# Two-layer model on one core: last stage recast in tiles of 128 tokens, and the projection's squares moved from GpSimd to ScalarE

## The chip, the cores and the metric

The kernel runs on one core of a Trainium2 chip. The metric is the device time of one execution, in microseconds (us); lower is better. A core has TensorE (PE, with its weight loads as PEld), VectorE (DVE), ScalarE (ACT), GpSimd (POOL) and SyncE (SP), each with an instruction queue of its own, and DMA engines that all of them share. Engines meet through semaphores only.

## What is computed

Tokens: 8 sequences of 1024, width 256, all float32. Layer 0 is causal attention with a gated mixture of experts; layer 1 is a gated delta rule with another mixture as gate. The parts that the change touches are in layer 1:

```python
xn = _layernorm(x)
q = silu(causal_conv(xn @ Wq));  k = silu(causal_conv(xn @ Wk));  v = silu(causal_conv(xn @ Wv))
q = q / max(sqrt(sum(q * q)), eps);  k = k / max(sqrt(sum(k * k)), eps)   # per head of 128
...
out = delta_rule(q, k, v, alpha, beta) * rms * o_norm_w * silu(xn @ Wg)
s = out @ Wo                                                             # [8192, 512] @ [512, 256]
g = _silu(ffn(xn))
x = x + s * g
```

## The kernel before

`two_layers` (L2163) runs nine stages one after the other. Each stage is a function with its own buffers and semaphores, and a barrier of all engines separates it from the next. Everything between stages goes through DRAM. Each engine's program is written out by hand, so the order in the code is the order in the queue. `this(n, per, k)` and `last(n, per, k)` give the count that a semaphore must have reached in turn n or in the turn before.

Two stages are touched.

**`project_l1`** (buffers `g_`) works on 16 chunks of 512 tokens, two per sequence (s = 0 and 1). A chunk has M = 20 blocks of 128 output channels: m = 0 to 15 are keys and queries (MQK = 16), 16 to 19 are values. For each m:
- PE makes `pP[m % 2]` (L1308: two float32 matmuls, four records of 512 columns in the profile), once ACT has copied block m-2 (`p_copied`).
- ACT copies it to `raw` (L1358) and, times the last tap, to `y` (L1360).
- DVE works in pairs of blocks: three taps for each of the two (L1407, six instructions), the short copies to `tail` (L1410), the maximum (L1414). A pair begins when ACT has copied both its blocks. After the pairs 6, 10, 14 and 18 it also weights a gate tile (L1420). Call one pair's start to the next pair's start a period.
- ACT applies Silu to `z` three blocks later (L1341: in the step for m it does block m-3), and SP stores z.
- POOL squares z into `sq` (L1268), for m below 16.
- PE adds the squares of four blocks up over channels (`sums`, L1281, four matmuls of 32 rows), called at m = 7, 11, 15 and 19. It also makes a gate tile of 512 columns (L1322) at m = 4, 8, 12, 16, the same size of work as one block.

At the end of a chunk PE turns the four value blocks, with ACT's copies in between, and the turned sums; DVE has nothing to do then until the next chunk's first block is copied.

**`finish_l1`** (buffers `i_`), the last stage, works on 16 chunks of 512 tokens: SP loads o (1 MB), x1 and gate (0.5 MB each) into two slots. PE turns all sixteen 128x128 blocks of o (L2126), ACT copies the four rows of them (L2144), PE multiplies four tiles of 128 tokens with Wo (L2132), DVE multiplies each by the gate (L2158) and at the end adds x1 over the whole chunk (L2160). POOL stores the chunk. There is one result buffer `y`: POOL waits for the store to land before it frees `y` (`y_free`, L2110 and L2111), and DVE's first multiplication of a chunk waits for that (L2155). `pY` has two buffers. In PE's queue the turning of chunk n+1 stands behind all four products of chunk n.

Of the kernel before, what the change touches and what calls it, by code (L numbers as in the profile page):

```python
# [7 lines left out]
P = 128  # L8
# [1162 lines left out]
def project_l1(nc, w, xnT_d, kq_d, v_d, silu_gate_d, nsq_d, ab_d):  # L1171
# [8 lines left out]
    with ExitStack() as ctx:  # L1180
# [75 lines left out]

        @block.gpsimd
        def _(pool):
            pool.sem_inc(squared, MQK)
            with pool.Fori(0, B) as b:  # L1260
                for s in range(2):
                    n = b * 2 + s
                    pool.wait_ge(g_made, last(n, T))
                    pool.dma_start(xT[:, s], xt[b, s]).then_inc(x_in[s], 16)
                    for m in range(MQK):
                        pool.wait_ge(z_ready, this(n, M, m + 1))
                        pool.wait_ge(summed, this(n, MQK, (m - 8) // 4 * 4 + 4))
                        pool.tensor_tensor(sq[:, m % 8], z[:, m % 4], z[:, m % 4], ALU.mult).then_inc(squared, 1)  # L1268

        @block.tensor  # L1270
        def _(pe):
# [29 lines left out]
            with pe.Fori(0, B) as b:  # L1301
                for s in range(2):
                    n = b * 2 + s
                    pe.wait_ge(x_in[s], b * 16 + 16)
                    for m in range(M):
                        pe.wait_ge(p_copied, this(n, M, m - 1))
                        for k in range(K2):
                            mm = pe.matmul(pP[:, m % 2], wp[:, k, m, :], xT[:, s, k, :], start=k == 0, stop=k == K2 - 1)  # L1308
                        mm.then_inc(p_made, 1)
                        if m >= 7 and m % 4 == 3:  # L1310
                            sums(pe, n, m - 7)
                        if m == 2:
                            pe.wait_ge(ab_ready, last(n, 1))
                            for t in range(T):
                                for k in range(K2):
                                    mm = pe.matmul(pAB[:, t * 16:(t + 1) * 16], xT[:, s, k, t * P:(t + 1) * P], wab[:, k, :], start=k == 0, stop=k == K2 - 1)
                            mm.then_inc(ab_made, 1)
                        if m in gate_after:
                            t = gate_after[m]
                            pe.wait_ge(g_silu, this(n, T, t - 1))  # L1320
                            for k in range(K2):
                                mm = pe.matmul(pG[:, t % 2], xT[:, s, k, t * P:(t + 1) * P], wgate[:, k, :], start=k == 0, stop=k == K2 - 1)  # L1322
                            mm.then_inc(g_made, 1)
                    for v in range(MV):
                        turn_v(pe, n, v)
                    turn_sums(pe, n)

        @block.scalar
        def _(act):
            for q, per in ((p_copied, M), (z_ready, M), (v_copied, MV), (g_silu, T), (ab_ready, 1), (nsq_ready, 1), (sums_copied, 1)):  # L1330
                act.sem_inc(q, per)

            def silu(act, n, m):

                act.wait_ge(conv_done, this(n, M, m + 1))
                if m < 4:
                    act.wait_ge(v_turned, last(n, MV, m + 1))
                else:
                    act.wait_ge(z_stored[m % 4], this(n, 16 * USES, 16 * (m // 4)))
                    act.wait_ge(squared, this(n, MQK, m - 3))  # L1340
                act.activation(z[:, m % 4], y[:, m % 4], AF.Silu).then_inc(z_ready, 1)  # L1341

            def copy_v(act, n, v):
                if v == 0:
# [5 lines left out]
            with act.Fori(0, B) as b:  # L1350
                for s in range(2):
                    n = b * 2 + s
                    for m in range(M + 3):
# [6 lines left out]
                            act.activation(y[:, m % 4], pP[:, m % 2], AF.Copy, scale=taps[:, m, 3:4]).then_inc(p_copied, 1)  # L1360
                        if m >= 3:
                            silu(act, n, m - 3)
                        if m == 5:
                            act.wait_ge(ab_stored, last(n, 16))
                            act.wait_ge(ab_made, this(n, 1))
                            act.copy(ab[:], pAB[:, 0:T * 16].rearrange("p (t e) -> p t e", t=T)).then_inc(ab_ready, 1)
# [694 lines left out]

def finish_l1(nc, w, o_d, x1_d, gate_d, out):

    B, N, D = out.shape
    C, V = 512, 512
    T, K4 = C // P, V // P
    with ExitStack() as ctx:  # L2067
        sb, ps, sem = _memory(nc, ctx, "i_")
        ident = sb("ident", [P, P])
        wo = sb("wo", [P, K4, D])  # L2070
        o = sb("o", [P, 2, T, V])
        x1 = sb("x1", [P, 2, T, D])
        gate = sb("gate", [P, 2, T, D])
        oT = sb("oT", [P, K4, C])
        y = sb("y", [P, T, D])
        pT = ps("pT", [P, K4, C])
        pY = ps("pY", [P, 2, 512])
        weights_in, in_, stored = sem("weights_in"), [sem("in0"), sem("in1")], sem("stored")
        turned, oT_ready, made, gated, y_ready = sem("turned"), sem("oT_ready"), sem("made"), sem("gated"), sem("y_ready")
        y_free = sem("y_free")  # L2080
        block = ctx.enter_context(nc.Block())

        def tiles(a):
            return a.rearrange("(b c t p) d -> b c p t d", b=B, c=2, p=P)

        ot, xt, gt = tiles(o_d), tiles(x1_d), tiles(gate_d)
        yt = out.rearrange("b (c t p) d -> b c p t d", c=2, p=P)

        @block.sync
        def _(sp):  # L2090
            sp.dma_start(ident[:], w["ident"]).then_inc(weights_in, 16)
            sp.dma_start(wo[:], w["wo1"]).then_inc(weights_in, 16)  # L2092
            with sp.Fori(0, B) as b:
                for s in range(2):
                    n = b * 2 + s

                    sp.wait_ge(y_ready, last(n, 1, 0) + 1)
                    sp.dma_start(o[:, s], ot[b, s]).then_inc(in_[s], 16)  # L2098
                    sp.dma_start(x1[:, s], xt[b, s]).then_inc(in_[s], 16)  # L2099
                    sp.dma_start(gate[:, s], gt[b, s]).then_inc(in_[s], 16)  # L2100

        @block.gpsimd
        def _(pool):
            pool.sem_inc(y_free, 1)
            with pool.Fori(0, B) as b:
                for s in range(2):
                    n = b * 2 + s
                    pool.wait_ge(y_ready, this(n, 1) + 1)
                    pool.dma_start(yt[b, s], y[:]).then_inc(stored, 16)  # L2109
                    pool.wait_ge(stored, n * 16 + 16)  # L2110
                    pool.sem_inc(y_free, 1)  # L2111
            pool.wait_ge(stored, 32 * B)

        @block.tensor
        def _(pe):
            for q, per in ((turned, 1), (made, T)):
                pe.sem_inc(q, per)
            pe.wait_ge(weights_in, 32)
            with pe.Fori(0, B) as b:
                for s in range(2):  # L2120
                    n = b * 2 + s
                    pe.wait_ge(in_[s], b * 48 + 48)
                    pe.wait_ge(oT_ready, last(n, 1))
                    for k in range(K4):
                        for t in range(T):
                            mm = pe.transpose(pT[:, k, t * P:(t + 1) * P], o[:, s, t, k * P:(k + 1) * P], ident[:])  # L2126
                    mm.then_inc(turned, 1)
                    pe.wait_ge(oT_ready, this(n, 1))
                    for t in range(T):
                        pe.wait_ge(gated, this(n, T, t - 1))  # L2130
                        for k in range(K4):
                            mm = pe.matmul(pY[:, t % 2, 0:D], oT[:, k, t * P:(t + 1) * P], wo[:, k, :], start=k == 0, stop=k == K4 - 1)  # L2132
                        mm.then_inc(made, 1)

        @block.scalar
        def _(act):
            act.sem_inc(oT_ready, 1)
            with act.Fori(0, B) as b:
                for s in range(2):
                    n = b * 2 + s  # L2140
                    act.wait_ge(turned, this(n, 1))
                    act.wait_ge(made, last(n, T))
                    for k in range(K4):
                        cp = act.copy(oT[:, k], pT[:, k])  # L2144
                    cp.then_inc(oT_ready, 1)

        @block.vector
        def _(dve):

            dve.sem_inc(y_ready, 2)  # L2150
            dve.sem_inc(gated, T)
            with dve.Fori(0, B) as b:
                for s in range(2):
                    n = b * 2 + s
                    dve.wait_ge(y_free, last(n, 1))  # L2155
                    for t in range(T):
                        dve.wait_ge(made, this(n, T, t + 1))  # L2157
                        dve.tensor_tensor(y[:, t], pY[:, t % 2, 0:D], gate[:, s, t], ALU.mult).then_inc(gated, 1)  # L2158
                    dve.wait_ge(gated, this(n, T))
                    dve.tensor_tensor(y[:], y[:], x1[:, s], ALU.add).then_inc(y_ready, 1)  # L2160


def two_layers(nc, x, w, out):  # L2163
# [98 lines left out]
```

## Time and profile before

| | |
|---|---|
| time, median of 3 runs | 7920.14 us (7919.37 to 7920.35) |
| the profiled execution's own time | 7920.61 us |
| its span, first to last instruction | 7919.1 us |
| mean granted TensorE clock | 0.864 of full speed |
| busy: PE, DVE, ACT, POOL | 6293.9, 4116.9, 3144.3, 1022.8 us |
| stage `project_l1`, first to last L1407 | 4584.6 to 5841.3 us |
| stage `finish_l1`, first L2126 to the end of the span | 7640.2 to 7919.1 us |

The profile gives durations of one execution. Its engines' busy times are unions over time; a group's mean is that of single instructions, which can overlap in their pipeline. The granted clock has two levels, shown as 1.00 (2.4 GHz) and 0.50 (1.2 GHz).

### The profile page before, as it was taken

How to read it: one execution, taken by the hardware profiler on the slowest of the kernel's cores; microseconds unless marked ns; L12 is line 12 of the kernel's file. 1: busy time of each engine (PE TensorE's matmuls, PEld its weight loads, DVE VectorE, ACT ScalarE, POOL GpSimd, SP SyncE). 2: the span in 40 equal slices, each digit the busy share in tenths (PEclk: the TensorE clock that was granted, in tenths of full speed). 3: DMA queues.
4: the chain of work that ended last, by engine and by line, in shares of the span. 5: the costliest groups of instructions: out<-in, count | busy, mean ns of one | idle time of the engine just before them, and what ended most of it. 6: DMA issues, size and time to landing. Idle time of an engine off the chain costs nothing. (4 is left out here: it accounts for less than half of the span.)

```text
span 7919.1 us, 109602 instructions
## 1 busy us (share of the span) xinstructions
PE 6293.9 (79%) x35306; PEld 3908.5 (49%) x35306; DVE 4116.9 (52%) x7330; ACT 3144.3 (40%) x6113; POOL 1022.8 (13%) x935
## 2 busy tenths in 40 slices
PE   7777389999978886888888867777747888888876
PEld 4444233333344454445444433333326888888865
DVE  3333576666711111222222268787867777777731
ACT  2222057777732221111111144444435566665631
POOL 0000000000024333000000022222210111111110
PEclk8888689999989998999899988888867888888888
DMA  2122122222223333000100022222233333333334
GB/s 80 68 73 69 40 62 59 59 59 57 48 62 71 63 69 78 32 32 32 47 32 32 24 94 85 89 86 89 85 82 111 115 119 109 115 119 119 109 116 138
DMA packets 683865, 599.76 MB, mean 76 GB/s; under 512 B 264400, under 2 KB 564048, under 8 KB 674656
## 3 DMA queue, kind: packets, MB, share of 16 engines
q1 hardware_dynamic: 644448, 509.31, 21.0%
q0 software_dynamic: 38400, 83.91, 4.5%
q8 instruction: 229, 3.75, 0.2%
q14 instruction: 276, 2.26, 0.1%
q10 hardware_dynamic: 512, 0.53, 0.0%
HBM read 362.79 MB, written 230.82 MB: 75 GB/s over the span
## 5 line engine op out<-in xcount | busy, mean ns | idle before, releaser
L708 DVE TENSOR_REDUCE c_mx<-c_p 128x1 f32<-128x512 f32 (+3 forms) x1216 | 757.3, 659 | 342.1 <-PE c_p L576 177.0
L1407 DVE SCALAR_TENSOR_TENSOR g_y<-g_raw,g_taps,g_y 128x512 f32<-128x512 f32 x960 | 828.5, 929 | 15.7 <-DVEq L1406 7.0
L682 ACT ACTIVATE c_pr<-c_p 128x512 f32<-128x512 f32 (+1 forms) x1216 | 662.9, 577 | 323.6 <-PE c_p L590 201.3
L1308 PE MATMUL g_pP<-g_xT,g_wp 128*128 128x512 f32 x1280 | 638.9, 647 | 20.8 <-DMA g_norm_w<-norm_w 19.0
L574 PE MATMUL c_p<-c_ks,c_qs 96*128 96x512 bf16 (+3 forms) x1536 | 491.7, 342 | 102.1 <-DMA c_ks<-queries_keys 48.2
L590 PE MATMUL c_p<-c_qs,c_ks 120*128 120x512 bf16 (+3 forms) x1536 | 472.2, 331 | 45.1 <-ACT c_pr L682 43.0
L1308 PEld LDWEIGHTS g_pP<-g_xT,g_wp 128*128 128x128 f32 x1280 | 258.3, 208 | 373.0 <-issue 309.4
L1268 POOL TENSOR_TENSOR g_sq<-g_z 128x512 f32<-128x512 f32 x256 | 314.7, 1229 | 944.0 <-ACT g_z L1341 943.7
L574 PEld LDWEIGHTS c_p<-c_ks,c_qs 96*128 96x128 bf16 x1536 | 149.9, 98 | 466.7 <-DVE c_mx L708 290.1
L1760 PE MATMUL j_pS<-j_S,j_kq 128*128 128x64 f32 x1024 | 194.4, 369 | 228.6 <-DVE j_S L2047 227.8
L886 DVE TENSOR_TENSOR e_hid<-e_pU,e_gel 128x512 f32<-128x512 f32 x128 | 88.5, 692 | 528.7 <-PE e_pU L848 396.2
L1048 PE MATMUL f_pG<-f_xnT,f_wg 128*128 128x512 f32 x640 | 345.4, 666 | 14.4 <-ACT f_cT L1090 11.8
L1341 ACT ACTIVATE g_z<-g_y 128x512 f32<-128x512 f32 x320 | 198.0, 628 | 374.1 <-DVE g_y L1414 374.1
L844 PE MATMUL e_pG<-e_xT,e_wg 128*128 128x512 f32 x512 | 278.8, 672 | 83.4 <-ACT e_xT L865 83.4
L1164 DVE TENSOR_TENSOR f_hid<-f_pU,f_sil 128x512 f32<-128x512 f32 x160 | 110.7, 692 | 430.3 <-PE f_pU L1052 429.3
L607 PE MATMUL c_pT<-c_pr,c_vs 128*32 128x512 f32 (+3 forms) x3072 | 331.5, 505 | 0.0
L1052 PE MATMUL f_pU<-f_xnT,f_wu 128*128 128x512 f32 x640 | 306.1, 601 | 0.2
L1093 ACT ACTIVATE f_sil<-f_pG 128x512 f32<-128x512 f32 x160 | 95.5, 597 | 525.1 <-PE f_pG L1048 525.0
L1760 PEld LDWEIGHTS j_pS<-j_S,j_kq 128*128 128x128 f32 x1024 | 184.4, 279 | 235.4 <-issue 179.6
L1062 PE MATMUL f_pA<-f_wd,f_hid 128*128 128x256 f32 x1280 | 280.5, 380 | 13.8 <-DVE f_hid L1168 13.8
L1358 ACT COPY g_raw<-g_pP 128x512 f32<-128x512 f32 x320 | 187.0, 584 | 232.5 <-PE g_pP L1308 231.9
L1738 POOL TENSOR_TENSOR j_rr<-j_ss,j_tc 128x8 f32<-128x8 f32 x64 | 95.0, 1485 | 1393.0 <-DVE j_ss L2000 1393.0
(312 smaller groups left out, 12776.9 us busy)
## 6 DMA issues: line engine op xcount, KB each, us to landing
delta_keys_queries<-g_z SPq DMA_DIRECT2D x256, 256.0 KB, 2.3
j_kq<-delta_keys_queries SPq DMA_DIRECT2D x64, 1024.0 KB
j_kf<-delta_keys_queries SPq DMA_DIRECT2D x66, 512.0 KB, 4.5
j_al<-alpha SPq DMA_DIRECT2D x66, 512.0 KB, 4.7
queries_keys<-a_parts SPq DMA_DIRECT2D x64, 384.0 KB, 2.4
delta_values<-g_vn SPq DMA_DIRECT2D x16, 1024.0 KB, 4.3
silu_gate<-g_gate_w SPq DMA_DIRECT2D x16, 1024.0 KB, 6.3
j_v<-delta_values SPq DMA_DIRECT2D x64, 256.0 KB
```

The lines of the kernel that those rows point to most:

```text
L574: mm = pe.matmul(o, qs[0:R, e, h + j, q * P:(q + 1) * P], ks[0:R, e, h + j, c:c + width], start=True, stop=not diagonal)
L590: mm = pe.matmul(o, ks[0:R2, g, h + j, k * P:(k + 1) * P], qs[0:R2, g, h + j, c:c + width], start=True, stop=c != k * P)
L607: mm = pe.matmul(pT[j * G:(j + 1) * G, half, c - half * W:c - half * W + width], vs[:, g % 2, k, j, :], pr[:, u % RING, x:x + width], star ...
L682: act.activation(pr[:, u % RING, 0:nh * width], p2[:, u % 3, 0:nh * width], AF.Exp).then_inc(exp_done, 1)
L708: dve.tensor_reduce(mx[:, h:h + nh, q, c // W], p1[:, turns1[u] % 2, 0:nh * width].rearrange("p (j n) -> p j n", j=nh), AX.X, ALU.max).the ...
L1048: mm = pe.matmul(pG[:], wg[:, k, m, :], xnT[:, k, :], start=k == 0, stop=k == K2 - 1)
L1052: mm = pe.matmul(pU[:], wu[:, k, m, :], xnT[:, k, :], start=k == 0, stop=k == K2 - 1)
L1062: mm = pe.matmul(pA[:, t % 2, 0:D], hid[:, m, t * P:(t + 1) * P], wd[:, m, :], start=m == 0, stop=m == M - 1)
L1268: pool.tensor_tensor(sq[:, m % 8], z[:, m % 4], z[:, m % 4], ALU.mult).then_inc(squared, 1)
L1308: mm = pe.matmul(pP[:, m % 2], wp[:, k, m, :], xT[:, s, k, :], start=k == 0, stop=k == K2 - 1)
L1407: dve.scalar_tensor_tensor(y[:, m % 4], raw[:, m % 4, tap:C + tap], taps[:, m, tap:tap + 1], y[:, m % 4], ALU.mult, ALU.add).then_inc(tile ...
L1760: mm = pe.matmul(pS[:, 0, h * V:(h + 1) * V], kq[:, s, h, 0, :], S[:, b, h, :], start=True, stop=True)
```

## The change

In `finish_l1` the work goes by tiles of 128 tokens. `turn` makes the four turned blocks of one tile, one ACT copy moves them, `multiply` makes its product. PE's queue turns tile t+1 and then multiplies tile t. There are four slots for the loads, four result buffers, four each of `pT`, `oT` and `pY`. POOL has no part in the stage: SP issues each store and behind it the loads into the same slot. SP waits for a chunk's result, not for its store; DVE waits for the store of four chunks before (`stored[s]`).

In `project_l1` POOL only issues the loads of x. ACT squares block m-4 in its step for m, right behind the Silu of block m-3. PE's `sums` stand one block later: behind block 8, 12, 16 and after block 19.

```diff
@@ project_l1
-            pool.sem_inc(squared, MQK)
-                    for m in range(MQK):
-                        pool.wait_ge(z_ready, this(n, M, m + 1))
-                        pool.wait_ge(summed, this(n, MQK, (m - 8) // 4 * 4 + 4))
-                        pool.tensor_tensor(sq[:, m % 8], z[:, m % 4], z[:, m % 4], ALU.mult).then_inc(squared, 1)
...
-                        if m >= 7 and m % 4 == 3:
-                            sums(pe, n, m - 7)
+                        if m >= 8 and m % 4 == 0:
+                            sums(pe, n, m - 8)
...
+                    sums(pe, n, MQK - 4)
                     for v in range(MV):
                         turn_v(pe, n, v)
...
+            def square(act, n, m):
+
+                act.wait_ge(z_ready, this(n, M, m + 1))
+                act.wait_ge(summed, this(n, MQK, (m - 8) // 4 * 4 + 4))
+                act.activation(sq[:, m % 8], z[:, m % 4], AF.Square).then_inc(squared, 1)
...
                             silu(act, n, m - 3)
+                        if 4 <= m < MQK + 4:
+                            square(act, n, m - 4)
@@ finish_l1
+            for s in range(R):
+                load(s, s)
+            with sp.Fori(0, NC // R - 1) as c:
+                for s in range(R):
+                    store(c, s)
+                    load((c + 1) * R + s, s)
...
+            def turn(c, s, t):
+
+                if t == 0:
+                    pe.wait_ge(in_[s], c * 48 + 48)
+                pe.wait_ge(oT_ready, (c * R + s) * T + t + 1)
+                for k in range(K4):
+                    mm = pe.transpose(pT[:, t, k, :], o[:, s, t, k * P:(k + 1) * P], ident[:])
+                mm.then_inc(turned, 1)
+
+            def multiply(c, s, t):
+                pe.wait_ge(gated, (c * R + s) * T + t + 1)
+                pe.wait_ge(oT_ready, (c * R + s) * T + t + T + 1)
+                for k in range(K4):
+                    mm = pe.matmul(pY[:, t, 0:D], oT[:, t, k, :], wo[:, k, :], start=k == 0, stop=k == K4 - 1)
+                mm.then_inc(made, 1)
...
+            with pe.Fori(0, NC // R - 1) as c:
+                for s in range(R):
+                    for t in range(T):
+                        turn_next(c, s, t)
+                        multiply(c, s, t)
...
+                        act.wait_ge(turned, m + T + 1)
+                        act.wait_ge(made, m + 1)
+                        act.copy(oT[:, t].rearrange("p k n -> p (k n)"), pT[:, t].rearrange("p k n -> p (k n)")).then_inc(oT_ready, 1)
...
+                    dve.wait_ge(in_[s], c * 48 + 48)
+                    dve.wait_ge(stored[s], c * 16 + 16)
+                    for t in range(T):
+                        dve.wait_ge(made, n * T + t + T + 1)
+                        dve.tensor_tensor(y[:, s, t], pY[:, t, 0:D], gate[:, s, t], ALU.mult).then_inc(gated, 1)
+                    dve.wait_ge(gated, n * T + 2 * T)
+                    dve.tensor_tensor(y[:, s], y[:, s], x1[:, s], ALU.add).then_inc(y_ready, 1)
```

PE's queue in the projection, from block 7 of a chunk on, before (the ISA and REGISTER_ALU rows are waits and their arithmetic):

```order
L1308 MATMUL g_pP<-g_xT,g_wp 128x512 x2
L1277 ISA
L1281 MATMUL g_pN<-g_sq,g_onehot 32x512 x4
L1306 REGISTER_ALU
L1308 MATMUL g_pP<-g_xT,g_wp 128x512 x2
L1320 REGISTER_ALU
L1322 MATMUL g_pG<-g_wgate,g_xT 128x512 x2
L1306 REGISTER_ALU
L1308 MATMUL g_pP<-g_xT,g_wp 128x512 x2
```

The same place now, again from block 7 on:

```order
L1303 MATMUL g_pP<-g_xT,g_wp 128x512 x2
L1301 REGISTER_ALU
L1303 MATMUL g_pP<-g_xT,g_wp 128x512 x2
L1272 ISA
L1276 MATMUL g_pN<-g_sq,g_onehot 32x512 x4
L1315 REGISTER_ALU
L1317 MATMUL g_pG<-g_wgate,g_xT 128x512 x2
L1301 REGISTER_ALU
L1303 MATMUL g_pP<-g_xT,g_wp 128x512 x2
```

The sums stood ahead of block 8 and now stand behind it, so that the sums and the gate tile both lie between blocks 8 and 9.

ScalarE's queue in the projection in the middle of a chunk, two steps, now; before, the two g_sq rows were not there:

```order
L1343 ACTIVATE g_sq<-g_z 128x512
L1358 REGISTER_ALU
L1360 COPY g_raw<-g_pP 128x512
L1362 ACTIVATE g_y<-g_pP,g_taps 128x512
L1336 REGISTER_ALU
L1337 ACTIVATE g_z<-g_y 128x512
L1343 ACTIVATE g_sq<-g_z 128x512
```

A square stands behind each Silu and ahead of the next block's two copies; no other kind of row has come in with it.

PE's queue in the last stage, the head of a chunk before:

```order
L2126 MATMUL i_pT<-i_ident,i_o 128x128 x16
L2128 REGISTER_ALU
L2130 ISA
L2132 MATMUL i_pY<-i_wo,i_oT 128x256 x4
L2130 REGISTER_ALU
L2132 MATMUL i_pY<-i_wo,i_oT 128x256 x4
```

And now, at the head of the loop:

```order
L2134 MATMUL i_pT<-i_ident,i_o 128x128 x4
L2138 REGISTER_ALU
L2139 REGISTER_ALU
L2141 MATMUL i_pY<-i_wo,i_oT 128x256 x4
L2132 REGISTER_ALU
L2134 MATMUL i_pT<-i_ident,i_o 128x128 x4
L2139 REGISTER_ALU
L2141 MATMUL i_pY<-i_wo,i_oT 128x256 x4
```

Four turnings (of the next tile) stand ahead of each product, where sixteen stood ahead of four products.

## Rows read from the trace of the kernel before

**Rows 1.** Chain of waits, last stage: start us, us, what
```profile
7640.20 3.48 PE i_pT L2126 x16
...
7657.31 8.75 DMA out<-i_y
...
7666.71 5.42 PE i_pY L2132 x16
...
7674.54 8.90 DMA out<-i_y
```

**Rows 2.** Timeline, last stage: start us, us, engine, line, operation, [idle before, releaser]
```profile
7653.14 0.42 DVE L2158 TENSOR_TENSOR i_y<-i_pY,i_gate 128x256 f32<-128x256 f32 x1 [1.30 <-PE i_pY L2132]
...
7654.66 1.91 PE L2126 MATMUL i_pT<-i_ident,i_o 128*128 128x128 f32 x16
...
7658.89 3.72 PE L2132 MATMUL i_pY<-i_wo,i_oT 128*128 128x256 f32 x16 [2.31 <-ACT i_oT L2144]
...
7911.39 1.23 DVE L2160 TENSOR_TENSOR i_y<-i_y,i_x 128x1024 f32<-128x1024 f32 x1
7913.27 0.75 POOL L2109 DMA_DIRECT2D out<-i_y  x1 [12.15 <-DVE i_y L2160]
```

**Rows 3.** Busy time by stretch, both stages
```profile
core 0: us, PE busy (x) PEld busy (x) DVE busy (x) ACT busy (x) POOL busy (x), PEclk, DMA share, GB/s
7636.00:7644.00 8.00, 3.47 (x16) 3.23 (x16) 0.00 (x0) 0.21 (x1) 0.00 (x0) 0.54 1.08 371
7674.10:7677.50 3.40, 1.33 (x6) 1.22 (x7) 0.00 (x0) 1.94 (x4) 0.78 (x1) 1.00 0.61 167
7677.50:7680.90 3.40, 3.40 (x10) 2.69 (x9) 0.00 (x0) 0.00 (x0) 0.00 (x0) 0.50 0.90 312
...
4851.20:4854.70 3.50, 3.50 (x5) 1.44 (x5) 3.42 (x10) 0.69 (x2) 0.16 (x1) 0.51 0.00 0
```

**Rows 4.** Timeline of VectorE in one chunk of the projection
```profile
4744.52 4.06 DVE L1407 SCALAR_TENSOR_TENSOR g_y<-g_raw,g_taps,g_y 128x512 f32<-128x512 f32 x6
...
4756.18 5.63 DVE L1407 SCALAR_TENSOR_TENSOR g_y<-g_raw,g_taps,g_y 128x512 f32<-128x512 f32 x6 [0.15 <-DVEq L1406]
...
4762.79 5.63 DVE L1407 SCALAR_TENSOR_TENSOR g_y<-g_raw,g_taps,g_y 128x512 f32<-128x512 f32 x6 [0.15 <-DVEq L1406]
...
4768.42 0.41 DVE L1414 TENSOR_SCALAR g_y<-g_y 128x512 f32<-128x512 f32 x1
...
4769.15 0.68 DVE L1420 TENSOR_TENSOR g_gate_w<-g_gate,g_norm_w 128x512 f32<-128x512 f32 x1
...
4776.45 5.63 DVE L1407 SCALAR_TENSOR_TENSOR g_y<-g_raw,g_taps,g_y 128x512 f32<-128x512 f32 x6 [0.15 <-DVEq L1406]
```

**Rows 5.** Timeline of GpSimd in the same chunk
```profile
4751.39 1.27 POOL L1268 TENSOR_TENSOR g_sq<-g_z 128x512 f32<-128x512 f32 x1 [0.18 <-ACT g_z L1341]
```

**Rows 6.** Timeline of ScalarE, then of PE, in the same chunk
```profile
4768.94 0.63 ACT L1341 ACTIVATE g_z<-g_y 128x512 f32<-128x512 f32 x1 [0.49 <-DVE g_y L1414]
4769.48 0.57 ACT L1358 COPY g_raw<-g_pP 128x512 f32<-128x512 f32 x1
4769.94 0.69 ACT L1360 ACTIVATE g_y<-g_pP,g_taps 128x512 f32<-128x512 f32 x1
4770.52 0.63 ACT L1341 ACTIVATE g_z<-g_y 128x512 f32<-128x512 f32 x1
...
4772.32 1.06 PE L1281 MATMUL g_pN<-g_sq,g_onehot 128*32 128x512 f32 x8 [1.65 <-POOL g_sq L1268]
4773.32 1.99 PE L1308 MATMUL g_pP<-g_xT,g_wp 128*128 128x512 f32 x4
4775.14 1.88 PE L1322 MATMUL g_pG<-g_wgate,g_xT 128*128 128x512 f32 x4
```

**Rows 7.** Groups of ScalarE's instructions: count | busy us, mean ns | idle before
```profile
L865 ACT ACT_TABLE_LOAD x32 | 41.1, 1283 | 331.5 <-PE e_pT L836 331.5
```

**Rows 8.** DMA issues: queue, count, size, us to landing
```profile
normed<-a_xn SPq DMA_DIRECT2D x16, 512.0 KB, 2.9
```

More of the change, by code:

```diff
@@ L1329, in _ @@
         def _(act):
-            for q, per in ((p_copied, M), (z_ready, M), (v_copied, MV), (g_silu, T), (ab_ready, 1), (nsq_ready, 1), (sums_copied, 1)):
+            for q, per in ((p_copied, M), (z_ready, M), (v_copied, MV), (g_silu, T), (ab_ready, 1), (nsq_ready, 1), (sums_copied, 1), (squared, MQK)):
                 act.sem_inc(q, per)
@@ L2064, in finish_l1 @@
     B, N, D = out.shape
-    C, V = 512, 512
-    T, K4 = C // P, V // P
+    V, R, T = 512, 4, 4
+    K4 = V // P
+    NC = B * N // (T * P)
     with ExitStack() as ctx:
@@ L2070, in finish_l1 @@
         wo = sb("wo", [P, K4, D])
[L2071 to L2080, printed above, removed]
+        o = sb("o", [P, R, T, V])
+        x1 = sb("x1", [P, R, T, D])
+        gate = sb("gate", [P, R, T, D])
+        oT = sb("oT", [P, T, K4, P])
+        y = sb("y", [P, R, T, D])
+        pT = ps("pT", [P, T, K4, P])
+        pY = ps("pY", [P, T, 512])
+        weights_in, turned, oT_ready, made, gated, y_ready = (
+            sem(x) for x in ("weights_in", "turned", "oT_ready", "made", "gated", "y_ready"))
+        in_ = [sem(f"in{s}") for s in range(R)]
+        stored = [sem(f"stored{s}") for s in range(R)]
         block = ctx.enter_context(nc.Block())
         def tiles(a):
-            return a.rearrange("(b c t p) d -> b c p t d", b=B, c=2, p=P)
+            return a.rearrange("(n t p) d -> n p t d", t=T, p=P)
         ot, xt, gt = tiles(o_d), tiles(x1_d), tiles(gate_d)
-        yt = out.rearrange("b (c t p) d -> b c p t d", c=2, p=P)
+        yt = out.rearrange("b (c t p) d -> b c p t d", t=T, p=P)
         @block.sync
@@ L2092, in _ @@
             sp.dma_start(wo[:], w["wo1"]).then_inc(weights_in, 16)
[L2093 to L2112, printed above, removed]
+            for s in range(R):
+                sp.sem_inc(stored[s], 16)
@@ new lines, in load, with store @@
+            def load(n, s):
+                sp.dma_start(o[:, s], ot[n]).then_inc(in_[s], 16)
+                sp.dma_start(x1[:, s], xt[n]).then_inc(in_[s], 16)
+                sp.dma_start(gate[:, s], gt[n]).then_inc(in_[s], 16)
+            def store(c, s):
+                sp.wait_ge(y_ready, c * R + s + R + 1)
+                sp.dma_start(yt[c * (R // 2) + s // 2, s % 2], y[:, s]).then_inc(stored[s], 16)
+            for s in range(R):
[4 more added lines that the diff above has]
+                    load((c + 1) * R + s, s)
@@ L2114, in _ @@
+            for s in range(R):
+                store(NC // R - 1, s)
+            for s in range(R):
+                sp.wait_ge(stored[s], 16 * (NC // R) + 16)
         @block.tensor
         def _(pe):
-            for q, per in ((turned, 1), (made, T)):
-                pe.sem_inc(q, per)
-            pe.wait_ge(weights_in, 32)
[L2119 to L2128, printed above, removed]
-                    for t in range(T):
[L2130 to L2133, printed above, removed]
+            pe.sem_inc(turned, T)
@@ new lines, in _ @@
+            pe.sem_inc(made, T)
+            def turn(c, s, t):
[11 more added lines that the diff above has]
+                mm.then_inc(made, 1)
@@ new lines, in turn_next @@
+            def turn_next(c, s, t):
+                k = s * T + t + 1
+                turn(c + k // (R * T), k // T % R, k % T)
+            pe.wait_ge(weights_in, 32)
+            turn(0, 0, 0)
+            with pe.Fori(0, NC // R - 1) as c:
+                for s in range(R):
+                    for t in range(T):
+                        turn_next(c, s, t)
+                        multiply(c, s, t)
+            for s in range(R):
+                for t in range(T):
+                    if (s, t) != (R - 1, T - 1):
+                        turn_next(NC // R - 1, s, t)
+                    multiply(NC // R - 1, s, t)
@@ L2135, in _ @@
         @block.scalar
         def _(act):
[L2137 to L2145, printed above, removed]
+            act.sem_inc(oT_ready, T)
+            with act.Fori(0, NC // R) as c:
+                for s in range(R):
+                    for t in range(T):
+                        m = (c * R + s) * T + t
+                        act.wait_ge(turned, m + T + 1)
+                        act.wait_ge(made, m + 1)
+                        act.copy(oT[:, t].rearrange("p k n -> p (k n)"), pT[:, t].rearrange("p k n -> p (k n)")).then_inc(oT_ready, 1)
@@ L2147, in _ @@
         @block.vector
         def _(dve):
-            dve.sem_inc(y_ready, 2)
+            dve.sem_inc(y_ready, R)
             dve.sem_inc(gated, T)
[L2152 to L2155, printed above, removed]
+            with dve.Fori(0, NC // R) as c:
+                for s in range(R):
+                    n = c * R + s
+                    dve.wait_ge(in_[s], c * 48 + 48)
+                    dve.wait_ge(stored[s], c * 16 + 16)
@@ L2156, in _ @@
                     for t in range(T):
[L2157 to L2160, printed above, removed]
+                        dve.wait_ge(made, n * T + t + T + 1)
+                        dve.tensor_tensor(y[:, s, t], pY[:, t, 0:D], gate[:, s, t], ALU.mult).then_inc(gated, 1)
```

## The prediction

> **What bounds the two stages now.** I read the page first for the places of the stages, then for the last stage the chain of waits, its timeline and the busy time by stretch; for the projection the timeline engine by engine, since its chain does not stand in the page.
>
> The last stage is a ring of waits. From one store to the next the chain goes store 8.75 us, four DVE and PE steps, PE's product 5.42 us, the addition, the next store: 7674.54 - 7657.31 = 17.2 us a chunk [rows 1]. The reader should see that the store of the one `y` buffer takes half of it and that nothing of the next chunk's second half runs beside it. PE's own work is much less. At the full clock the sixteen turnings take 1.91 us and two tiles alone 3.72 us [rows 2]; where tiles follow each other DVE gets one every 1.30 + 0.42 = 1.72 us [rows 2]. A chunk is then 1.91 + 4 x 1.72 = 8.8 us.
>
> The projection is bound by DVE inside a chunk. Its pairs follow each other with 0.15 us between them, and the period is 4762.79 - 4756.18 = 6.61 us, of which the six taps are 5.63 us [rows 4]. The same six instructions take 4.06 us at a chunk's start [rows 4], when POOL has nothing to square. A square takes POOL 1.27 us [rows 5], and two of them fall into most periods; each costs DVE (5.63 - 4.06) / 2 = 0.78 us. Without POOL the period would be 6.61 - 1.57 = 5.04 us. The trace covers this well: the fast groups stand only where no square runs.
>
> **Last stage, part by part.** Removed: the wait for the store (four buffers now, so a store has four chunks' time), the wait for the turn of a whole chunk, and the half-clock stretches behind those waits (7677.5 to 7680.9 at 0.50 [rows 3]). What is late next? Three candidates for one chunk:
> - PE: 4 x (0.48 + 1.72) = 8.8 us. A tile's turning, 1.91 / 4 = 0.48, is in line on PE, and its copy by ACT, 0.57 us for a copy of that shape [rows 6], lies under the neighbour's 1.72.
> - DMA: 1 + 0.5 + 0.5 MB in, 0.5 out, 2.62 million bytes. With all engines busy the trace shows 371 GB/s [rows 3], so 7.1 us; even at the 312 GB/s of a stretch with both directions [rows 3] it is 8.4. Covered by PE, but narrowly.
> - DVE: four times 0.42 and 1.23 [rows 2], about 3 us. SP issues four DMAs a chunk; each load waits behind the chunk's result alone, and it is for four chunks later. Neither binds.
>
> So PE sets 64 x 2.20 = 140.8 us. It begins at 7640.20 as now [rows 1], since the first chunk's loads are issued in the same order. The first turnings run at half clock as they do now (3.48 for what later takes 1.91), which costs 1.6. Behind the last product come 0.42 + 1.23. That is 144.1 us where now 7640.20 to 7912.62 are spent, the end of the last addition (7911.39 + 1.23 [rows 2]): 272.4 - 144.1 = 128.3 saved. The tail: now 7919.1 - 7912.6 = 6.5 us for POOL's issue and landing; by SP an issue and 2.9 us for 512 KB [rows 8], with some 0.9 for the issue and the end, so 2 to 3 saved; I take 2. Against it, 64 tiles have more waits, for which the trace has no row in such density: 0 to 0.1 us a tile, I take 4 us in all. **Last stage: 126 saved**; at worst, if the copy of each tile were not hidden after all (0.6 and a hand-over of 0.1 or so, 64 times), about 80; at best 130.
>
> **Projection, part by part.** ScalarE: sixteen squares a chunk. No row shows a Square; the nearest is Silu of the same shape, 0.63 us, next instruction 0.54 after its start [rows 6]. A step is then 0.46 + 0.58 + 2 x 0.54 = 2.1 us, two steps 4.3 and with a gate tile 4.8 against DVE's 5.04, or 5.7 with the weighting of 0.68 [rows 4]. ACT isn't the bound, but has little room. Moving the loads of x ahead of the squares in POOL's queue costs nothing: nobody waits for x but at the very start. The end of a chunk keeps its order: the last sums wait for the last square, which ACT makes three Silus before its copy of the sums.
>
> Now the sums. In queue order PE has block 8, sums, gate tile, block 9, and the sums wait for the square of block 3, which ACT makes right behind the Silu of block 4. That Silu waits for DVE's first maximum of the pair (4, 5). From the end of that maximum, call it E:
> - Silu starts 0.11 later (4768.83 to 4768.94), the square 0.54 behind, and ends 0.63 after: E + 1.28; sums start a hand-over like Silu's later, at E + 1.35 or a little more.
> - Sums 1.00, the distance of 4772.32 to 4773.32 [rows 6]; gate tile 1.72: it has as many columns as a tile of the last stage, and as a block of the projection, whose distance to the gate tile, 4775.14 - 4773.32, is 1.82 with the start in it.
> - Block 9: raw copy can begin 1.98 after the first record's start [rows 6]: E + 6.05. Copies 0.46 + 0.69: E + 7.2. DVE's taps of pair (8, 9) begin 0.15 to 0.2 later (0.15 is the wait ahead of the taps [rows 4]): E + 7.37.
> - DVE itself needs 6.61 - 5.63 - 0.41 = 0.57 from E to the next taps [rows 4], so it would be ready at E + 0.57 + 5.04 + 0.68 = E + 6.3. So **PE's queue is the bound by 1.1 us there**, a wait in place of the one removed.
> - The taps to the next E: 4.06 + 0.41 = 4.47. The cycle of four blocks is 7.37 + 4.47 = 11.84 us.
>
> A chunk has three such cycles (blocks 8, 12, 16) and three free periods of 5.04 before them. Now the first free one is 5.04, two are 6.61, and a cycle is 4776.45 - 4762.79 = 13.66 [rows 4]. Saved a chunk: 2 x 1.57 + 3 x (13.66 - 11.84) = 8.6; in 16 chunks 138 us.
>
> **The clock** takes part of it back. In each cycle PE does 5 x 1.72 + 1.00 = 9.6 of 11.84 us and stands idle for the rest, some 2.1 in one piece ahead of the sums (the last record drains meanwhile). In the trace an idle time of 2.3 us in the last stage (within 7674.1 to 7677.5, PE busy 1.33 of 3.4 at 1.00) is followed by 3.4 us at 0.50, and one of 1.65 ahead of the sums at 4772.32 by none: the block behind it still takes 1.99 for four records [rows 3, 6]. Such a stretch (4851.2 to 4854.7 is one behind sums [rows 3]) would lie on sums, gate tile and block 9, the very path, and cost 3.4 / 2 = 1.7 us. 2.1 is nearer to 2.3 than to 1.65, so I take two of three cycles: 32 x 1.7 = 54. **Projection: 138 - 54 = 84 saved**, between 138 (none) and 138 - 82 = 56 (all 48).
>
> The Trainium skill, "TensorE: Matmul & The Clock Gate", section "Why this matters for your kernels", speaks against this term: it lets throughput fall only behind idle gaps longer than these. By the rule the 54 us would not be lost; the row at 7677.5 says that a gap of this kind can be enough.
>
> **Sum.** 7919.1 - 126 - 84 = 7709 span. The profiled execution took 7920.61, so 1.5 us lie outside its span, and it is 0.5 above the median: 7919.1 + 1.5 - 210 - 0.5 = **7710 us**, 2.7% less.
>
> **Rivals.**
> - Full clock through the projection's cycles: 7710 - 54 = 7656. For it: PE is busier than now. Against it: the row at 7677.5. This is also what the page's rule gives. 0.2.
> - Half clock behind every idle time: 7710 + 28 = 7738. 0.13.
> - DVE stays the bound in the projection: the block after the sums comes in time, as Square is quicker than Silu or E falls earlier. Each chunk then saves 8 x 1.5 = 11.7, in all 187: 7710 - (187 - 84) = 7607. Against it stands the queue order. 0.08.
> - The last stage does not overlap as its name says: each tile waits for its own copy, or loads and stores in SP's one queue hold each other up. 126 becomes 80: 7756. 0.05.
> - Slower than before: Square and Silu alternate on ACT. If they need different tables, each square brings two loads of 1283 ns [rows 7], 2 x 256 x 1.28 = 657 us, of which ACT's room hides perhaps 100: 7710 + 557 = 8267. It decides against the change from 210 / 256 = 0.8 us extra per square on, less than one load. Against it: the queue as built has no load between them. 0.02; as much again for a mishap that eats just the gain.
>
> **How the numbers follow.** Forecast 0.5, with the rivals as given. The likeliest gives the time. The range takes in the full-clock case and the slow last stage with a margin for the unknown waits: 7650 to 7765, leaving out DVE-bound and slower. Differences under 0.2%, 16 us, are about what a measurement of this kernel can tell from none. Faster 0.96, same 0.02, slower 0.02.
>
> **What the next profile would show.** Taps groups of 4.06 us everywhere, which proves POOL's share; periods of about 5.04 up to pair (6, 7), then pairs (8, 9), (12, 13), (16, 17) late, DVE idle for 1 to 3 us ahead of them with ACT's copy as releaser, and PE idle about 2 us with the square as releaser ahead of the sums. Chunks of the last stage 8.8 us apart, PE without gaps, at clock 1.00 but for its first few us. Wrong would be: L1407 groups still above 4.1 us without POOL (then the slow groups have another cause); no idle time of DVE in the cycles (then the queue argument falls); or last-stage idle time of PE released by `i_gate` or by ACT's copy.

## The result, and the profile after

| | before | after |
|---|---|---|
| time, median | 7920.25 us (7919.37 to 7928.59) | 7665.82 us (7660.12 to 7673.13) |
| ratio | | 0.9677, 95% interval 0.966 to 0.9694 |
| span of the profiled execution | 7919.1 us | 7662.7 us |
| mean granted clock | 0.864 | 0.878 |
| busy PE, DVE, ACT, POOL | 6293.9, 4116.9, 3144.3, 1022.8 us | 6206.2, 3921.4, 3272.7, 696.4 us |

The change makes the kernel 3.2% faster. The spans differ by 256.4 us. The projection's taps take from 4584.03 to 5718.65, 1134.6 us, where they took from 4584.59 to 5842.01, 1257.4: 122.8 us. The last stage, from its first turning to the end, takes 7662.7 - 7516.5 = 146.2 us instead of 278.9: 132.7 us. Together 255.5; the rest of the program moved by 1 us.

**The last stage.** The chain of waits in it after the change, as before in [rows 1] (start us, us, what):

```profile
7516.50 1.94 PE i_pT L2134 x8
7518.44 2.68 PE i_pY L2141 x8
7521.55 1.73 PE i_pY L2141 x8
7523.72 1.73 PE i_pY L2141 x8
...
7653.67 3.47 PE i_pY L2141 x16
```

The stores are gone from the chain. What is left is PE, one tile every 7523.72 - 7521.55 = 2.17 us. Busy time by stretch (us, then busy PE, PEld, DVE, ACT, POOL, with granted clock, DMA share and GB/s at the end), as [rows 3]:

```profile
7518.80:7655.00 136.20, 136.20 (x751) 120.02 (x751) 44.69 (x77) 36.67 (x63) 0.00 (x0) 1.00 0.86 280
...
7560.00:7570.00 10.00, 10.00 (x58) 8.88 (x57) 3.35 (x6) 2.93 (x5) 0.00 (x0) 1.00 0.94 305
```

PE has no idle time for 136 us and keeps the full clock. The DMA engines are busy for 86% of it and for 94% in its middle, which leaves little room for a faster PE; no run here has one. The end, as [rows 2]:

```profile
7657.62 1.23 DVE L2185 TENSOR_TENSOR i_y<-i_y,i_x 128x1024 f32<-128x1024 f32 x1
7658.88 0.37 SPq L2110 DMA_DIRECT2D out<-i_y  x1
```

From the last addition's end to the end of the span it is now 7662.7 - 7658.85 = 3.9 us, where it was 6.5.

**The projection.** VectorE's timeline in a chunk where PE kept its clock, as [rows 4] (the columns are those of a timeline):

```profile
4813.39 4.07 DVE L1411 SCALAR_TENSOR_TENSOR g_y<-g_raw,g_taps,g_y 128x512 f32<-128x512 f32 x6
...
4818.49 4.06 DVE L1411 SCALAR_TENSOR_TENSOR g_y<-g_raw,g_taps,g_y 128x512 f32<-128x512 f32 x6
...
4823.28 0.68 DVE L1424 TENSOR_TENSOR g_gate_w<-g_gate,g_norm_w 128x512 f32<-128x512 f32 x1
...
4825.20 0.17 DVE L1406 COPY g_raw<-g_tail 128x3 f32<-128x3 f32 x1 [1.15 <-ACT g_y L1362]
4825.32 4.06 DVE L1411 SCALAR_TENSOR_TENSOR g_y<-g_raw,g_taps,g_y 128x512 f32<-128x512 f32 x6
...
4830.42 4.06 DVE L1411 SCALAR_TENSOR_TENSOR g_y<-g_raw,g_taps,g_y 128x512 f32<-128x512 f32 x6
```

All taps take 4.06 us. The free period is 5.10 (5.04 in chunks with s = 0), the one behind pair (6, 7) is 6.83, and DVE stands idle for 1.15 us in it, until ACT has copied block 9. PE in the same cycle, as the last three of [rows 6]:

```profile
4819.25 1.06 PE L1276 MATMUL g_pN<-g_sq,g_onehot 128*32 128x512 f32 x8 [1.79 <-ACT g_sq L1343]
4820.25 1.98 PE L1317 MATMUL g_pG<-g_wgate,g_xT 128*128 128x512 f32 x4
4822.07 7.23 PE L1303 MATMUL g_pP<-g_xT,g_wp 128*128 128x512 f32 x16
```

PE waits 1.79 us for the square, makes sums and gate tile, and only then block 9. That is the new wait of the forecast. In another chunk the clock falls behind it:

```profile
4890.96 1.25 PE L1276 MATMUL g_pN<-g_sq,g_onehot 128*32 128x512 f32 x8 [1.97 <-ACT g_sq L1343]
4892.15 3.44 PE L1317 MATMUL g_pG<-g_wgate,g_xT 128*128 128x512 f32 x4
```

```profile
4892.00:4895.40 3.40, 3.40 (x8) 1.48 (x5) 3.40 (x9) 1.00 (x2) 0.00 (x0) 0.54 0.38 111
```

There the gate tile takes 3.44 us at a clock of 0.54, and VectorE's period, from the starts of its taps (4890.14 to 4898.67), is 8.53 instead of 6.88. Over all 48 cycles such long periods, over 8 us, occur ten times, and at the same ten places the granted clock falls behind the sums.

The length of PE's idle time does not say which places these are. Ahead of the ten it is 1.77 to 2.17 us, ahead of the 38 without a fall 1.78 to 2.18. Here is one of the longest, with the gate tile behind it at the full clock:

```profile
4916.74 1.06 PE L1276 MATMUL g_pN<-g_sq,g_onehot 128*32 128x512 f32 x8 [2.16 <-ACT g_sq L1343]
4917.74 1.98 PE L1317 MATMUL g_pG<-g_wgate,g_xT 128*128 128x512 f32 x4
```

What else decides stays open.

### The profile page after: what moved, and what is told of

The parts are those of the page before. It is cut to its first block and busy times, and to the rows that moved or that the text cites. A ratio compares the mean times of both kernels' runs of the same rounds, so it can differ in the third digit from the quotient of the medians.

```text
span 7662.7 us, 109337 instructions
## 1 busy us (share of the span) xinstructions
PE 6206.2 (81%) x35306; PEld 3856.0 (50%) x35306; DVE 3921.4 (51%) x7330; ACT 3272.7 (43%) x6369; POOL 696.4 (9%) x663
## 5 line engine op out<-in xcount | busy, mean ns | idle before, releaser
L1411 DVE SCALAR_TENSOR_TENSOR g_y<-g_raw,g_taps,g_y 128x512 f32<-128x512 f32 x960 | 650.3, 746 | 10.5 <-DVEq L1410 6.7
L1303 PE MATMUL g_pP<-g_xT,g_wp 128*128 128x512 f32 x1280 | 598.4, 614 | 33.3 <-DMA g_norm_w<-norm_w 18.8
L1062 PEld LDWEIGHTS f_pA<-f_wd,f_hid 128*128 128x128 f32 x1280 | 241.9, 190 | 59.2 <-issue 26.9
L848 PE MATMUL e_pU<-e_xT,e_wu 128*128 128x512 f32 x512 | 255.8, 624 | 0.0
L854 PE MATMUL e_pD<-e_wd,e_hid 128*128 128x256 f32 x1024 | 229.6, 382 | 25.1 <-DVE e_hid L886 25.1
```

Of the source, the lines that this page charges most:

```text
L1062: mm = pe.matmul(pA[:, t % 2, 0:D], hid[:, m, t * P:(t + 1) * P], wd[:, m, :], start=m == 0, stop=m == M - 1)
L1411: dve.scalar_tensor_tensor(y[:, m % 4], raw[:, m % 4, tap:C + tap], taps[:, m, tap:tap + 1], y[:, m % 4], ALU.mult, ALU.add).then_inc(tile ...
```

## The experiments

Times are medians on the chip unless said otherwise. The kernel before, run again beside them, took 7914.3 us beside the first four kernels and 7916.7 beside the others, where the result above has 7920.25; so a few us between a kernel here and the changed kernel's 7665.8 say nothing.

**One part at a time.** `finish_l1` taken from the kernel before, and in the second run `project_l1`, each whole.

> The projection as changed, the last stage as before. My theory: the two parts do not touch each other, and the projection's part is 122.8 us by the traces (last tap ends at 5842.0 before, 5718.65 after), so about 7920.2 - 123 = 7797 us. Rival (the parts depend on each other, by the clock or by memory traffic): more than 10 us away from that.

> The last stage as changed, the projection as before. My theory: 278.9 us of the stage become 146.2, so about 7920.2 - 132.7 = 7787.5 us, and with the projection alone the two savings add up to that of the whole change within 5 us. Rival: they do not add up.

The projection alone gives 7792.7 us, 121.6 less than its kernel before (ratio 0.9846, 0.9827 to 0.9864); the last stage alone 7788.1, 126.3 less (0.984, 0.9821 to 0.986). The product of the ratios, 0.9688, is that of the whole change, 0.9677, within their intervals. Each time lies within 5 us of the one expected. The two savings add up to 247.9 us where the whole change saved 254.4; that is 6.5 apart and not within the 5 that I gave, but less than the intervals can tell. No dependence of the parts shows.

**Where the sums stand in PE's queue.** First back to their old places, then one block further on:

```diff
-                        if m >= 8 and m % 4 == 0:
-                            sums(pe, n, m - 8)
+                        if m >= 7 and m % 4 == 3:
+                            sums(pe, n, m - 7)
...
-                    sums(pe, n, MQK - 4)
```

> The changed kernel with PE's sums at their old places, behind blocks 7, 11, 15 and 19. My theory (what sets the three cycles of a chunk is PE's queue: everything that stands behind the sums starts only after ScalarE's square): block 8 now also stands behind the sums, 1.72 us more in each of 48 cycles, and the longer idle time ahead of the sums, 1.9 + 1.7 = 3.6 us, brings a 3.4 us stretch at half clock in most cycles, another 1.7. 83 to 165 us slower: 7750 to 7830 us; VectorE's long periods 8.5 to 10.2 us in place of 6.83. Rival (VectorE or ScalarE sets the cycle, the place of the sums does not matter): within 10 us of 7666.

7837.4 us (ratio 0.9901, 0.9883 to 0.9919), 172 slower than the whole change and 7 more than the top of my range. PE at the second sums of a chunk, behind block 11:

```profile
4865.52 1.94 PE L1276 MATMUL g_pN<-g_sq,g_onehot 128*32 128x512 f32 x8 [3.79 <-ACT g_sq L1342]
4867.39 3.78 PE L1303 MATMUL g_pP<-g_xT,g_wp 128*128 128x512 f32 x4
4870.96 2.02 PE L1317 MATMUL g_pG<-g_wgate,g_xT 128*128 128x512 f32 x4
```

The idle time is 3.79 us, sums and block 12 then run at half clock, and VectorE's period there is 4876.07 - 4864.76 = 11.3 us although its taps take 4.06. My range had 3.4 us at half clock for a cycle; here it is twice that:

```profile
4864.40:4871.20 6.80, 5.68 (x13) 1.94 (x14) 5.76 (x14) 1.07 (x2) 0.00 (x0) 0.50 0.13 39
```

The squares on ScalarE without the move of the sums give back more than VectorE gains: the taps of all chunks take 5893.54 - 4590.66 = 1302.9 us, 45.5 more than in the kernel before. So the move by one block is not a detail of the change, it is what lets the gain through.

```diff
-                        if m >= 8 and m % 4 == 0:
-                            sums(pe, n, m - 8)
+                        if m >= 9 and m % 4 == 1:
+                            sums(pe, n, m - 9)
```

> The changed kernel with the sums one block later still, behind blocks 9, 13, 17 and 19, so that neither the gate tile nor block 9 stands behind them. My theory: no cycle is held by PE's queue; VectorE's periods are 5.04 us, or 5.72 with the weighting of a gate tile, in place of 6.83 to 8.58. Inside the chunks 836 us become 16 x (9 x 5.04 + 3 x 0.68) = 758 to 775: about 65 to 75 us faster, 7592 to 7602 us. Rival (ScalarE with its squares is now the bound): periods stay near 6.8 with ScalarE busy in them, 7666 us.

7591.4 us, ratio to the kernel before 0.9589 (0.9572 to 0.9607). This is 74 us faster than the changed kernel, just below my range, and the fastest of all. VectorE and PE in it:

```profile
4811.69 4.06 DVE L1411 SCALAR_TENSOR_TENSOR g_y<-g_raw,g_taps,g_y 128x512 f32<-128x512 f32 x6
...
4817.39 4.06 DVE L1411 SCALAR_TENSOR_TENSOR g_y<-g_raw,g_taps,g_y 128x512 f32<-128x512 f32 x6
...
4822.49 4.06 DVE L1411 SCALAR_TENSOR_TENSOR g_y<-g_raw,g_taps,g_y 128x512 f32<-128x512 f32 x6
```

```profile
4822.07 1.88 PE L1303 MATMUL g_pP<-g_xT,g_wp 128*128 128x512 f32 x4
4823.88 1.06 PE L1276 MATMUL g_pN<-g_sq,g_onehot 128*32 128x512 f32 x8
4824.88 3.70 PE L1303 MATMUL g_pP<-g_xT,g_wp 128*128 128x512 f32 x8
```

Periods are 5.70 and 5.10, the sums find their squares ready, and no period is long. ScalarE does the same work as in the changed kernel, so the rival, ScalarE as the bound, falls.

**Work for PE ahead of the sums.** Two matmuls whose result nobody reads:

```diff
                         if m >= 8 and m % 4 == 0:
+                            for _ in range(2):
+                                pe.matmul(pNT[:].rearrange("p t n -> p (t n)"), wp[:, 0, m, :], xT[:, s, 0, :], start=True, stop=True)
                             sums(pe, n, m - 8)
```

> The changed kernel with two extra float32 matmuls of 512 columns into an unused place ahead of the sums at blocks 8, 12 and 16, 1.72 us together, so that PE is busy nearly up to the square it waits for. My theory (the periods of 7.2 to 8.9 us are those in which the clock fell after PE's 1.9 us of idle time): all of them 6.83 to 6.9, the inside of the chunks 836 becomes 16 x 51.2 = 819, so 12 to 20 us faster than 7666. Rival (the extra work delays the sums, or the long periods have another cause): the same or slower.

7645.5 us, 20 faster than the changed kernel, with more work on PE. The ratio, 0.9658 (0.9642 to 0.9674), overlaps that of the changed kernel, but each of the four runs (at most 7650.7) is faster than each run of the changed kernel (at least 7660.1), and the trace shows the same. PE in it, the two extra matmuls (L1307) first:

```profile
4821.98 1.88 PE L1307 MATMUL g_pNT<-g_xT,g_wp 128*128 128x512 f32 x4
4824.01 1.07 PE L1276 MATMUL g_pN<-g_sq,g_onehot 128*32 128x512 f32 x8 [0.15 <-ACT g_sq L1345]
```

PE now waits 0.15 us or less for the square, and the clock falls at none of the 48 places; none of the periods is above 8 us, and the time inside the chunks (first to last tap group's start, all sixteen) is 819 us instead of 836. So the clock costs the changed kernel some 17 us there. Not all periods are the 6.83 to 6.9 that I expected: eight are 7.16 to 7.18, and since they are so at full clock in the changed kernel too, the clock is not their cause.

**GpSimd's work beside VectorE's taps.** POOL works on a private tile; nothing reads it or waits for it.

```diff
+                    for m in range(MQK):
+                        pool.wait_ge(z_ready, this(n, M, m + 1))
...
+                        after(pool, junk_step, pool.tensor_tensor(junk[:, 0], junk[:, 1], junk[:, 1], ALU.mult))
```

> The changed kernel, and POOL multiplies a private 128x512 tile with itself after each of the sixteen Silus of a chunk, as it did before, but nobody reads the product and nobody waits for it. My theory (POOL's elementwise work slows VectorE's taps by using what both use to reach SBUF, 0.78 us each): six taps 5.6 us again in place of 4.06 where two products fall into them; the free periods 6.6, cycles 11.9 + 1.6 = 13.5, so about 100 us slower than 7666, 7750 to 7780. Rival (the taps were slow because of z, sq or the waits between the engines, not because of POOL's work): 4.06 us and 7666 us.

> The same with one tensor input: POOL multiplies the private tile by 1.0. My theory (each tensor that POOL reads costs VectorE its share): about half, 0.4 us per instruction, six taps 4.8 us, some 50 us slower than 7666. Rival 1 (time of POOL counts, not its reads): 0.78 us per 1.25 us of POOL. Rival 2 (only instructions with two tensor inputs meet): 4.06 us, 7666.

One execution each: 7877.3 us and 7775.4 us. The taps, with two inputs and with one:

```profile
4760.77 5.66 DVE L1420 SCALAR_TENSOR_TENSOR g_y<-g_raw,g_taps,g_y 128x512 f32<-128x512 f32 x6 [0.15 <-DVEq L1419]
4767.41 5.63 DVE L1420 SCALAR_TENSOR_TENSOR g_y<-g_raw,g_taps,g_y 128x512 f32<-128x512 f32 x6 [0.15 <-DVEq L1419]
```

```profile
4752.47 4.77 DVE L1420 SCALAR_TENSOR_TENSOR g_y<-g_raw,g_taps,g_y 128x512 f32<-128x512 f32 x6 [0.15 <-DVEq L1419]
4758.22 4.77 DVE L1420 SCALAR_TENSOR_TENSOR g_y<-g_raw,g_taps,g_y 128x512 f32<-128x512 f32 x6 [0.15 <-DVEq L1419]
```

```profile
L1272 POOL TENSOR_TENSOR g_junk<-g_junk x256: 1030/1124/1545, 4592.3 to 5925.6; 128x512 f32<-128x512 f32 x128
```

```profile
L1272 POOL TENSOR_SCALAR g_junk<-g_junk x256: 1481/1724/2032, 4587.7 to 5825.1; 128x512 f32<-128x512 f32 x128
```

Work that shares no data with VectorE, and that VectorE never waits for, brings the 5.63 us back: it is POOL's own work, and neither z nor the hand-overs. With one input it costs (4.77 - 4.06) / 2 = 0.36 us per instruction instead of 0.78, although POOL is busy for longer with it (1724 ns against 1124, median). So the cost does not go by POOL's time, and both rivals of the second run fall. That it goes by the tensors read fits both runs; but they also differ in the kind of instruction, and no run reads two tensors with the kind that read one. The Trainium skill, "GPSIMD Engine Reference", section "1. Specifications", has VectorE's instructions with two SBUF inputs among those that contend with GpSimd; the taps are such instructions, and the trace agrees. The totals missed: the first by 97 us over the range, the second by 59 over the 7716 that I expected. I had not counted that PE's idle time ahead of the sums grows too: it is 3.5 to 3.8 us in the first run and mostly 2.6 to 2.9 in the second, where it was 1.8 to 2.2, and 48 and 38 of the 48 periods are over 8 us.

**The last stage's three ingredients.** Without the neighbour:

```diff
-                        turn_next(c, s, t)
+                        turn(c, s, t)
                         multiply(c, s, t)
```

> The changed kernel, but in the last stage PE turns tile t and then multiplies tile t itself, so nothing lies over ScalarE's copy. My theory: every one of 64 tiles waits 0.59 us for the copy and some 0.2 for the hand-over, and PE still idles for less than a quarter of its time, so the clock stays: 50 to 55 us slower, 7716 to 7721 us. Rival (the stage is near the memory rate anyway, 305 GB/s with a DMA share of 0.94 to 1.07 in its middle): 30 us or less.

7729.2 us, 63 slower. PE in it:

```profile
7566.15 1.99 PE L2141 MATMUL i_pY<-i_wo,i_oT 128*128 128x256 f32 x8 [0.75 <-ACT i_oT L2168]
```

A tile then takes 3.18 us, 1.01 more: PE waits 0.75 us for the copy of 0.59 and its hand-overs, and the other 0.26 I put down to records of PE that no longer overlap at the wait. I had what comes on top of the copy too small by 0.2. The clock stays, and the rival, at most 30 us, falls.

Two slots (`R = 2`), then four load slots with one `y`:

```diff
-    V, R, T = 512, 4, 4
+    V, R, T = 512, 2, 4
...
-                sp.dma_start(yt[c * (R // 2) + s // 2, s % 2], y[:, s]).then_inc(stored[s], 16)
+                sp.dma_start(yt[c, s], y[:, s]).then_inc(stored[s], 16)
```

> The changed kernel with two load slots and two result buffers in the last stage. My theory: a chunk's loads are issued when the result of the chunk two before is there, 8.7 - 1.7 - 2.2 = 4.8 us ahead of its first turning, and take about 8.5 us to land, so PE waits some 3.7 us for i_gate in 14 chunks, 52 us, and loses another 1.7 us behind each at half clock: 50 to 75 us slower, 7716 to 7741 us. Rival (two slots are enough, what helps is the order of tiles): 7666 us.

7775.0 us, 109 slower (ratio 0.9819, 0.9802 to 0.9835). PE at the head of two chunks:

```profile
7642.84 1.11 PE L2134 MATMUL i_pT<-i_ident,i_o 128*128 128x128 f32 x4 [5.32 <-DMA i_gate<-gate]
7643.74 3.62 PE L2141 MATMUL i_pY<-i_wo,i_oT 128*128 128x256 f32 x8
...
7658.91 1.11 PE L2134 MATMUL i_pT<-i_ident,i_o 128*128 128x128 f32 x4 [5.01 <-DMA i_gate<-gate]
```

The mechanism is right and the size was not: the wait is 4.6 to 6.2 us in the fourteen chunks, not 3.7, and turning and product behind it run at half clock, so that a chunk takes 7658.91 - 7642.84 = 16.1 us, hardly less than the 17.2 of before. The whole stage takes 7777.2 - 7520.9 = 256.3 us: of the 132.7 saved, the new order without the deeper loads brings 22.6. The old order with four slots was not run.

```diff
-        y = sb("y", [P, R, T, D])
+        y = sb("y", [P, 1, T, D])
...
-                    dve.wait_ge(stored[s], c * 16 + 16)
+                    dve.wait_ge(stored[0], n * 16 + 16)
```

> The changed kernel with four load slots but one result buffer, so that VectorE's first product of a chunk waits for the store of the chunk before. My theory: the store lands about 9 us after its issue behind the loads in the same queue, PE can run ahead by the four product buffers, one chunk of 8.7 us, so about 1 to 4 us a chunk are lost: 15 to 70 us slower, 7681 to 7736 us. Rival (the removed store wait was the whole gain, so it comes back in full): 17.2 us a chunk, 130 us slower.

7665.2 us: no difference from the changed kernel. VectorE does wait for each store, and makes up for it:

```profile
7567.74 0.75 DVE L2181 TENSOR_TENSOR i_y<-i_pY,i_gate 128x256 f32<-128x256 f32 x2 [3.62 <-DMA out<-i_y]
7568.93 0.42 DVE L2181 TENSOR_TENSOR i_y<-i_pY,i_gate 128x256 f32<-128x256 f32 x1 [0.44 <-PE i_pY L2139]
```

It waits 3.6 us, then takes two products at once, and PE has no idle time. So the four result buffers add nothing. Both my theory (15 to 70 us) and the rival (130 us) were wrong, and the number that failed is the store's: I had it land 9 us after its issue, but it takes 3.4 (median of 16), in this run as in the changed kernel. In the kernel before, where POOL issued it, it took 8.75 [rows 1]. That fall is as good a reason why the wait does no harm as the four product buffers `pY` are; neither was taken back by itself.

## Why the prediction was right

7710 was forecast and 7665.8 came: 44 us too high, within the range, but nearer to the first rival, full clock in the projection's cycles (7656), than to the forecast. By its own steps:

- **POOL's share of the taps**, 1.57 us a group: exact, 4.06 us everywhere, and shown by the private tile.
- **PE's queue as the new bound**: a cycle of 11.84 us was worked out, and at full clock it is 6.83 + 5.10 = 11.93, with PE waiting for the square and DVE for ACT's copy as named. Saved inside the chunks at full clock: 960.4 - 819 = 141 us, where the sum had 138. The runs with the sums earlier and later show that it is the queue.
- **The clock** is the step that was off: I took 32 of the 48 cycles at 1.7 us each, 54 us. The price was right (8.53 - 6.88 = 1.65), the count was not: ten, some 17 us inside the chunks. This one term is 37 of the 44 us. The fault lies in how I counted: I asked whether 2.1 us of idle time is nearer to a gap with a fall (2.3) or to one without (1.65), as if the length decided. PE's idle time came out at 1.8 to 2.2 us, and lengths with and without a fall lie over the same stretch. The trace of before could have told me; here 2.70 us have no fall behind them and 1.86 have one, block and gate tile taking 1.98 and 1.88 in the one case and the block 3.59 in the other:

```profile
4996.09 1.07 PE L1281 MATMUL g_pN<-g_sq,g_onehot 128*32 128x512 f32 x8 [2.70 <-POOL g_sq L1268]
4997.08 1.98 PE L1308 MATMUL g_pP<-g_xT,g_wp 128*128 128x512 f32 x4
4998.90 1.88 PE L1322 MATMUL g_pG<-g_wgate,g_xT 128*128 128x512 f32 x4
...
4850.01 1.06 PE L1281 MATMUL g_pN<-g_sq,g_onehot 128*32 128x512 f32 x8 [1.86 <-POOL g_sq L1268]
4851.01 3.59 PE L1308 MATMUL g_pP<-g_xT,g_wp 128*128 128x512 f32 x4
```

The Trainium skill, "TensorE: Matmul & The Clock Gate", section "Why this matters for your kernels", warns of idle gaps over some 3 us only. Its count of no falls would have given a nearer time than mine, 7656, but the trace does not agree with it either: a fall stands behind 1.97 us of idle time.

- **ScalarE has room for the squares**: a Square takes 0.63 us (median), the next instruction starts some 0.52 behind it, like Silu; with the sums one block later, VectorE's periods are as short as forecast with all the squares on ScalarE.
- **The last stage**: 126 forecast, 132.7 measured, the other 7 us. A tile takes 2.17 us rather than 2.20 and the waits that I charged 4 us for cost nothing. Copies lie under the neighbour, as the run without it shows. That PE would be the bound and not memory was right by a thin margin (DMA share 0.94).
- The removed store wait was named as the stage's bound. It was, in the old order; but the four result buffers that I named as its cure add nothing. With one buffer the wait is 3.6 us and harmless, since the store lands in 3.4 us instead of 8.75, or since PE has four product buffers ahead of it; which of the two, no run tells.
- A slip in the sum of the third rival (VectorE stays the bound): 8 x 1.5 is 12.0 and not 11.7, 192 us in all instead of 187, so its time is 7602 and not 7607. The forecast does not use it.

## What to carry to other kernels

When work moves to an engine in whose stream it comes later, look at what stands behind its consumer in the consumer's queue: here one block's place for the sums is worth 172 us in one direction and 74 in the other. Before an idle engine is given elementwise work, compare VectorE's instructions with and without it; a square that was free for GpSimd cost VectorE 0.78 us. And of several buffers added at once, try each alone: the deeper loads carried most of the last stage and the extra result buffers nothing.

## What the runs showed that was not expected

Filling an idle time of PE with matmuls whose result nobody reads made the kernel 20 us faster, since the clock no longer fell behind it. The cost of GpSimd's work to VectorE is 0.36 us for an instruction with one input of 128x512 and 0.78 for one with two, although the first runs half as long again. The length of an idle time alone does not tell whether the clock falls: 1.77 us had a fall behind it, and 2.18 us, and 2.70 in the kernel before, had none. And the same store of 512 KB landed 3.4 us after its issue by SP, where it had taken 8.75 by POOL.
